# A two-layer graph block on one core: reciprocal degrees spread by identity products for every batch, five mask buffers, halves at both ends, new orders

## The chip, the cores and the metric

The kernel runs on one core of a Trainium2 chip. The metric is the time on the device of one execution, in microseconds (us), the median of several executions.

## The reference

For each of 16 batches: x is 512 x 128 (float32), adj 512 x 512 (int32, symmetric in this input, about 1.6% ones and ones on the diagonal).

```
h = relu(layernorm(x))
mask_aug   = adj == 1
mask_punct = (adj == 1) & (adj != 1)        # always empty
deg[r]     = max(sum_i masks[r][i, j], 1)
conv(h)    = h @ w_root + b + sum_r ((masks[r]^T @ h) / deg[r]) @ w_rel[r]
h = elu(conv1(h)); h = elu(conv2(h))
out = x + h
```

The first relation is empty, so it adds only a product with zeros. The second is one 512x512 mask per batch, used by both layers.

## The kernel before

**Numbers.** A value that goes through TensorE is split into a rounded high part (float32r) and the low rest, so that the products keep float32 accuracy. The mask is exact. An aggregation is therefore 4 + 4 matmuls of 512 columns (high, then low; K = 4 blocks of 128 nodes); a product with a weight is 2 + 1 (high by weights_hi and weights_lo, low by weights_hi).

**One batch, layer by layer.** VectorE takes statistics of x (bn_stats, bn_aggr), GpSimd makes 1/sqrt(var + eps) and the shift, ScalarE normalises to h0 and rounds it (h0_hi), GpSimd takes the rest (h0_lo). TensorE transposes h0 (`transpose_h0`, L300). VectorE makes the mask from adj in two halves (`make_mask`, L540). TensorE sums the degrees (`sum_degrees`, L284: the mask is the loaded operand, 16 loads of 128x128, each with one column of ones), VectorE clamps and inverts (L575, L582). Aggregation: `aggregate_hi` L236, `aggregate_lo` L242 into `agg_ps`; VectorE multiplies by the row of reciprocal degrees (`divide_by_degree`, L527); ScalarE rounds (L428), GpSimd takes the rest (L704). Weight products into `v_ps`: `root_hi`/`rel_hi` (L249), `root_lo`/`rel_lo` (L254). Then exp (ScalarE, L437), clip (L443), elu (VectorE, L569), a transpose on TensorE (h1: L307, h2: L314), for layer 1 a rounding (L394, L423) and rests (L517, L698), for layer 2 the subtraction from x (`add_x`, L587) and the store.

**The reciprocal degrees.** They come out as one value per partition and are needed as a row, the same on all 128 partitions. For the first two batches (`PROMPT = 2`) TensorE spreads them (`spread_first_rdeg`, L291: four transposes of a column broadcast to 128x128, against the identity) and ScalarE copies the result (L398). For batches 2 to 15 they go to DRAM (`save_rdeg`, L184) and come back broadcast over the partitions (`spread_rdeg`, L190), both from SP's queue.

**Order of the work.** Each engine has its own list, written out by hand for the first batches and then as a `step(s)` repeated to the end. Semaphores hold the engines together. A TensorE step holds, in this order, second-layer work on batch s-1, first-layer work on s+1, and the degree sum and h0 transpose of s+2. SP's step is: save, store of batch s-4, spread, load of adj s+3, load of x s+6. Buffers: 3 of adj, 4 of masks and reciprocal rows, 2 of nearly all else. PSUM has one bank each for agg and v of either layer, for h0T, h1, h2 and the degrees.

Of the kernel before, what the change touches and what calls it, by code (L numbers as in the profile page):

```python
# [9 lines left out]
ALU = mybir.AluOpType  # L10
# [6 lines left out]
def graph_block_kernel(nc, x, adj, w_rel1, w_root1, b1, w_rel2, w_root2, b2, out):  # L17
# [4 lines left out]
    ADJ, MASKS, TWO = 3, 4, 2  # L22

    PROMPT = 2
# [7 lines left out]
    rdeg_all = nc.dram_tensor("rdeg_all", [BATCHES, N], F32).ap()  # L32

    def has(b):
        return 0 <= b < BATCHES

    with ExitStack() as ctx:
# [50 lines left out]
        deg = sb("deg", [P, K], F32)  # L88
# [12 lines left out]
        adj_loaded = [sem(f"adj_loaded{i}") for i in range(ADJ)]  # L101
# [7 lines left out]
        rstd_done = sem("rstd_done")  # L109
        h0_done = sem("h0_done")  # L110
        h0_hi_done = sem("h0_hi_done")
# [27 lines left out]
        rdeg_saved = [sem(f"rdeg_saved{i}") for i in range(TWO)]  # L139
        rdeg_row_loaded = [sem(f"rdeg_row_loaded{i}") for i in range(MASKS)]  # L140
# [13 lines left out]
        def transfers(b, buffers):  # L154

            return len(range(b, PROMPT - 1, -buffers))

# [3 lines left out]
        def _(sp):  # L161
# [16 lines left out]
            def store(b):  # L178
                wait(sp, out_done, b + 1)
                sp.dma_start(out_rows[b], out_sb[b % TWO][:]).then_inc(out_stored[b % TWO], 16)  # L180

            def save_rdeg(b):
                sp.wait_ge(rdeg_done, b + 1)
                sp.dma_start(rdeg_all[b].rearrange("(q c) -> q c", c=K), rdeg[b % TWO][:]  # L184
                             ).then_inc(rdeg_saved[b % TWO], 16)

            def spread_rdeg(b):
                sp.wait_ge(rdeg_saved[b % TWO], 16 * transfers(b, TWO))
                wait(sp, n_done[1], b - MASKS + 1)
                sp.dma_start(rdeg_row[b % MASKS][:], rdeg_all[b:b + 1, :].to_broadcast([P, N])  # L190
                             ).then_inc(rdeg_row_loaded[b % MASKS], 16)

            def step(s):
                if PROMPT <= s < BATCHES:
                    save_rdeg(s)
                if has(s - 4):
                    store(s - 4)
                if PROMPT <= s < BATCHES:
                    spread_rdeg(s)
                if has(s + 3):  # L200
                    load_adj(s + 3)
                if has(s + 6):
                    load_x(s + 6)

            load_x(0)
            load_adj(0)
            load_x(1)
            load_weights(0)
            load_adj(1)
            load_weights(1)  # L210
            load_x(2)
            load_x(3)
            load_adj(2)
            load_x(4)
            load_x(5)
            for s in range(BATCHES + 4):
                step(s)
            for i in range(TWO):
                sp.wait_ge(out_stored[i], 16 * BATCHES // TWO)

        @block.tensor
        def _(pe):
# [8 lines left out]
            def aggregate_hi(layer, b, h_hi, h_hi_done):  # L231
                wait(pe, n_done[layer], b)
                pe.wait_ge(h_hi_done, b + 1)
                pe.wait_ge(mask_done, b + 1)
                for k in range(K):
                    nc.tensor.matmul(agg_ps[layer][:], h_hi[b % TWO][:, k, :], mask[b % MASKS][:, k, :],  # L236
                                     start=(k == 0), stop=False)

            def aggregate_lo(layer, b, h_lo, h_lo_done):
                pe.wait_ge(h_lo_done, b + 1)  # L240
                for k in range(K):
                    mm = nc.tensor.matmul(agg_ps[layer][:], h_lo[b % TWO][:, k, :], mask[b % MASKS][:, k, :],  # L242
                                          start=False, stop=(k == K - 1))
                mm.then_inc(agg_done[layer], 1)

            def times_hi(layer, which, hT_hi, hT_hi_done, b):
                pe.wait_ge(hT_hi_done, b + 1)
                for w in (weights_hi, weights_lo):
                    nc.tensor.matmul(v_ps[layer][:], w[:, layer, which - REL, :], hT_hi[b % TWO][:],  # L249
                                     start=(which == ROOT and w is weights_hi), stop=False)  # L250

            def times_lo(layer, which, hT_lo, hT_lo_done, b):
                pe.wait_ge(hT_lo_done, b + 1)
                return nc.tensor.matmul(v_ps[layer][:], weights_hi[:, layer, which - REL, :], hT_lo[b % TWO][:],  # L254
                                        start=False, stop=(which == REL))

            def root_hi(layer, b, hT_hi, hT_hi_done):
# [4 lines left out]
                wait(pe, h_done[layer], b)  # L262
                times_hi(layer, ROOT, hT_hi, hT_hi_done, b)

            def root_lo(layer, b, hT_lo, hT_lo_done):
                times_lo(layer, ROOT, hT_lo, hT_lo_done, b)

            def rel_hi(layer, b):
                times_hi(layer, REL, nT_hi[layer], n_hi_done[layer], b)
# [47 lines left out]
            def step(s):  # L317
                if has(s - 1):
                    aggregate_hi(1, s - 1, minus_h1_hi, h1_hi_done)
                if has(s):  # L320
                    rel_lo(0, s)
# [440 lines left out]
```

## Time and profile before

| | us |
|---|---|
| median of 3 runs | 167.23 |
| lowest and highest | 166.89, 168.27 |
| the profiled execution, its time | 168.52 |
| its span | 166.7 |
| TensorE busy | 148.7 |
| ScalarE, GpSimd, VectorE busy | 122.5, 116.9, 115.6 |

The span runs from the first to the last instruction or transfer in the trace; the time of the same execution is 1.8 us longer. Busy times of TensorE are partly modelled: a matmul is shown as long as it is in the pipeline, so the distance from one start to the next, or the length of a block in the chain of waits, tells more than the mean of one.

### The profile page before, as it was taken

The page shows a single profiled execution, that of the slowest core. Times are in us where ns is not written, and L with a number is a line of the kernel's source. Part 1 is how long each engine was busy: PE and PEld are TensorE (multiplying, and loading weights), DVE is VectorE, ACT ScalarE, POOL GpSimd, SP SyncE. Part 2 cuts the span into 40 slices and gives each one's busy share as a digit, 9 for nine tenths or more (in the row PEclk, how much of TensorE's full clock was granted, in tenths as well). Part 3 has the DMA queues.
Part 4 walks back from the last instruction along what each step waited for, and adds up shares of the span by engine and source line. Part 5 has one row for each costly group of instructions (what it writes and reads, how often), then busy time and mean ns, then how long its engine had stood idle before and what let it go on. Part 6 is the DMA issues. An engine that isn't in the chain of part 4 may idle for free.

```text
span 166.7 us, 3144 instructions
## 1 busy us (share of the span) xinstructions
PE 148.7 (89%) x908; PEld 120.9 (73%) x908; DVE 115.6 (69%) x307; ACT 122.5 (73%) x230; POOL 116.9 (70%) x141
## 2 busy tenths in 40 slices
PE   0089989999999999899999999999999999998931
PEld 0087867878888868688888888888887879875610
DVE  1366849969678779587877778797978675655631
ACT  3346968798878879587978788797978784876530
POOL 2371996997979777696979797979797937465320
PEclk9999999999999999999999999999999999999985
DMA  4999992949877487959596979564866060402222
GB/s 162 290 339 351 351 349 51 310 68 238 181 178 255 110 273 107 324 114 272 151 244 191 188 238 191 176 187 155 148 237 125 1 128 1 109 23 63 63 63 63
DMA packets 30513, 29.46 MB, mean 177 GB/s; under 512 B 3360, under 2 KB 20512, under 8 KB 30496
## 3 DMA queue, kind: packets, MB, share of 16 engines
q1 hardware_dynamic: 30496, 29.26, 64.1%
q8 instruction: 7, 0.11, 0.4%
q14 instruction: 10, 0.08, 0.2%
HBM read 25.04 MB, written 4.22 MB: 176 GB/s over the span
## 4 chain that ended last, share of the span: by engine, by line
PE 75%; DMA 11%; issue 4%; DVE 3%; POOL 3%; ACT 2%; POOLq 1%; SPq 0%; DVEq 0%; ACTq 0%
PE agg_ps_l L236 16%; PE agg_ps_l L242 15%; PE v_ps_l L249 15%; PE deg_ps L284 9%; PE v_ps_l L254 8%; PE h0T_ps L300 4%; DMA adj_in<-in_adj_dram 4%; PE minus_h_ps L314 4%; DMA rdeg_all<-rdeg 3%; PE minus_h_ps L307 3%; DMA rdeg_row<-rdeg_all 3%; POOL minus_h1T_lo L698 2%; POOL nT_lo_l L704 1%; PE deg_ps L291 1%; ACT expT_l L437 1%
## 5 line engine op out<-in xcount | busy, mean ns | idle before, releaser
L704 POOL TENSOR_TENSOR nT_lo_l<-nT_l,nT_hi_l 128x512 fp32r<-128x512 f32 x32 | 45.4, 1417 | 27.8 <-ACT nT_hi_l L428 26.7
L406 ACT ACTIVATE h<-x_all,shift,rstd 128x128 f32<-128x128 f32 x64 | 26.3, 484 | 5.4 <-POOL shift L686 5.4
L527 DVE TENSOR_TENSOR nT_l<-agg_ps_l,rdeg_row 128x512 f32<-128x512 f32 x32 | 22.0, 688 | 11.1 <-DMA rdeg_row<-rdeg_all 8.8
L437 ACT ACTIVATE expT_l<-v_ps_l,bias 128x512 f32<-128x512 f32 x32 | 22.0, 686 | 7.9 <-PE v_ps_l L254 7.7
L428 ACT ACTIVATE nT_hi_l<-nT_l 128x512 fp32r<-128x512 f32 x32 | 20.2, 630 | 8.5 <-DVE nT_l L527 8.4
L284 PEld LDWEIGHTS deg_ps<-ones,mask 128*128 128x128 bf16 x256 | 16.8, 167 | 12.9 <-DVE mask L540 9.4
L284 PE MATMUL deg_ps<-ones,mask 128*128 128x1 bf16 x256 | 18.1, 200 | 8.8 <-DVE mask L540 8.8
L540 DVE TENSOR_SCALAR mask<-adj_in 128x1024 fp32r<-128x1024 int32 x32 | 23.0, 725 | 2.7 <-DMA adj_in<-in_adj_dram 2.6
L569 DVE SCALAR_TENSOR_TENSOR minus_h2T<-v_ps_l,bias,expT_l 128x512 f32<-128x512 f32 x16 | 12.0, 751 | 17.3 <-ACT expT_l L443 17.3
L692 POOL TENSOR_TENSOR h_lo<-h,h_hi 128x512 fp32r<-128x512 f32 x16 | 20.7, 1291 | 2.4 <-ACT h_hi L413 2.4
L698 POOL TENSOR_TENSOR minus_h1T_lo<-minus_h1T,minus_h1T_hi 128x512 fp32r<-128x512 f32 x16 | 20.7, 1296 | 2.0 <-ACT minus_h1T_hi L423 1.4
L443 ACT ACTIVATE expT_l<-expT_l 128x512 f32<-128x512 f32 x32 | 20.3, 634 | 1.0
L682 POOL TENSOR_TENSOR rstd<-var_eps,minus_half 128x4 f32<-128x4 f32 x16 | 20.4, 1273 | 0.0
L236 PE MATMUL agg_ps_l<-mask,h_hi 128*128 128x512 f32 x64 | 18.8, 417 | 1.2 <-DVE nT_l L527 1.2
L242 PE MATMUL agg_ps_l<-mask,h_lo 128*128 128x512 f32 x64 | 17.8, 400 | 0.0
L236 PE MATMUL agg_ps_l<-mask,minus_h_hi 128*128 128x512 f32 x64 | 17.5, 396 | 0.0
L242 PE MATMUL agg_ps_l<-mask,minus_h_lo 128*128 128x512 f32 x64 | 17.5, 395 | 0.0
L394 ACT ACTIVATE minus_h_hi<-minus_h_ps 128x512 fp32r<-128x512 f32 x16 | 9.6, 600 | 10.3 <-PE minus_h_ps L307 10.3
L549 DVE BATCH_NORM_STATS2 block_stats<-x_all 128x6 f32<-128x128 f32 x64 | 13.8, 278 | 3.6 <-DMA x_all<-in_x_dram 3.6
L236 PEld LDWEIGHTS agg_ps_l<-mask,h_hi 128*128 128x128 f32 x64 | 12.2, 197 | 4.8 <-DVE nT_l L527 2.2
L242 PEld LDWEIGHTS agg_ps_l<-mask,h_lo 128*128 128x128 f32 x64 | 12.5, 195 | 3.1
L249 PE MATMUL v_ps_l<-nT_hi_l,weights_hi 128*128 128x512 f32 x32 | 14.3, 446 | 0.0
(60 smaller groups left out, 284.5 us busy)
## 6 DMA issues: line engine op xcount, KB each, us to landing
adj_in<-in_adj_dram SPq DMA_DIRECT2D x16, 1024.0 KB, 7.6
x_all<-in_x_dram SPq DMA_DIRECT2D x16, 256.0 KB, 7.7
out_dram<-out_sb SPq DMA_DIRECT2D x16, 256.0 KB, 2.6
rdeg_row<-rdeg_all SPq DMA_DIRECT2D x14, 256.0 KB, 5.0
weights<-in_L_gnn_w_rel_dram SPq DMA_DIRECT2D x2, 128.0 KB, 6.5
rdeg_all<-rdeg SPq DMA_DIRECT2D x14, 2.0 KB, 4.3
weights<-in_L_gnn_w_root_dram SPq DMA_DIRECT2D x2, 64.0 KB, 6.2
bias_in<-in_L_gnn_b_dram SPq DMA_DIRECT2D x2, 0.5 KB, 5.9
```

What stands on the lines that cost most here:

```text
L236: nc.tensor.matmul(agg_ps[layer][:], h_hi[b % TWO][:, k, :], mask[b % MASKS][:, k, :], start=(k == 0), stop=False)
L242: mm = nc.tensor.matmul(agg_ps[layer][:], h_lo[b % TWO][:, k, :], mask[b % MASKS][:, k, :], start=False, stop=(k == K - 1))
L249: nc.tensor.matmul(v_ps[layer][:], w[:, layer, which - REL, :], hT_hi[b % TWO][:], start=(which == ROOT and w is weights_hi), stop=False)
L284: mm = nc.tensor.matmul(deg_ps[:, c:c + 1], halves[:, k, c, :, 1], ones[:], start=(k == 0), stop=(k == K - 1))
L406: a = nc.scalar.activation(h0[b % TWO][:, k, :], x_block(b, k), ACT.Relu, bias=shift[b % TWO][:, k:k + 1], scale=rstd[b % TWO][:, k:k + 1])
L437: nc.scalar.activation(expT[layer][:], v_ps[layer][:], ACT.Exp, bias=bias[:, layer:layer + 1], scale=(1.0, -1.0)[layer]).then_inc(exp_done ...
L527: nc.vector.tensor_tensor(nT[layer][b % TWO][:], agg_ps[layer][:], rdeg_row[b % MASKS][:], ALU.mult).then_inc(n_done[layer], 1)
L540: ts = nc.vector.tensor_scalar(mask[b % MASKS][:, ks, :], adj_in[b % ADJ][:, ks, :], 1.0, None, ALU.is_equal)
L682: nc.gpsimd.tensor_tensor(rstd[b % TWO][:], var_eps[b % TWO][:], minus_half[:], ALU.pow).then_inc(pow_done, 1)
L692: nc.gpsimd.tensor_tensor(h0_lo[b % TWO][:], h0[b % TWO][:], h0_hi[b % TWO][:].bitcast(F32), ALU.subtract).then_inc(h0_lo_done, 1)
L698: nc.gpsimd.tensor_tensor(minus_h1T_lo[b % TWO][:], minus_h1T[b % TWO][:], minus_h1T_hi[b % TWO][:].bitcast(F32), ALU.subtract).then_inc(h ...
L704: nc.gpsimd.tensor_tensor(nT_lo[layer][b % TWO][:], nT[layer][b % TWO][:], nT_hi[layer][b % TWO][:].bitcast(F32), ALU.subtract).then_inc(n ...
```

## The change

- Reciprocal degrees of every batch are spread by identity products on TensorE and copied by ScalarE. The trip through DRAM is gone, and so is PROMPT. The copy is now contiguous, because the degree sum takes its columns in order (`c * P` to `(c + 1) * P`) and no longer every fourth.
- Adjacency is loaded in halves with a semaphore each, and `mask_done` counts halves. Masks and reciprocal rows have five buffers, `deg` two. VectorE makes both halves of mask s at the head of step s.
- The first batch: normalising, rounding and the first high aggregation in halves. Before the first sum TensorE makes 28 transposes of the identity (`raise_clock`).
- The last batch: the second layer in column halves, the second half in the banks of layer 1; the last rest of n is on VectorE (`rest_last_n`); the output is stored in halves.
- All lists are new: prologue, step and the last three batches are written out anew on each engine.

```diff
-    ADJ, MASKS, TWO = 3, 4, 2
-    PROMPT = 2
+    ADJ, MASKS, TWO = 3, 5, 2
...
-            def load_adj(b):
-                wait(sp, mask_done, b - ADJ + 1)
-                sp.dma_start(adj_in[b % ADJ][:], adj_rows[b]).then_inc(adj_loaded[b % ADJ], 16)
+            def load_adj(b, half):
+                wait(sp, mask_done, 2 * (b - ADJ + 1))
+                sp.dma_start(adj_in[b % ADJ][:, blocks(half), :], adj_rows[b][:, blocks(half), :]
+                             ).then_inc(adj_loaded[b % ADJ][half], 16)
...
-            def save_rdeg(b):
-            def spread_rdeg(b):          # both on SP, through DRAM
...
+            def raise_clock():
+                pe.wait_ge(constants_set, 1)
+                for i in range(28):
+                    nc.tensor.transpose(deg_ps[:, i % K * P:(i % K + 1) * P], ident[:], ident[:])
...
             def sum_degrees(b):
-                wait(pe, deg_done, b)
-                wait(pe, rdeg_row_done, min(b, PROMPT))
-                halves = mask[b % MASKS][:].bitcast(BF16).rearrange("p k (q c t) -> p k c q t", c=K, t=2)
+                wait(pe, rdeg_row_done, b)
+                halves = mask[b % MASKS][:].bitcast(BF16).rearrange("p k (j t) -> p k j t", t=2)
                 for c in range(K):
                     for k in range(K):
-                        mm = nc.tensor.matmul(deg_ps[:, c:c + 1], halves[:, k, c, :, 1], ones[:],
+                        mm = nc.tensor.matmul(deg_ps[:, c:c + 1], halves[:, k, c * P:(c + 1) * P, 1], ones[:],
...
-            def spread_first_rdeg(b):
+            def spread_rdeg(b):
                 pe.wait_ge(rdeg_done, b + 1)
                 for c in range(K):
                     mm = nc.tensor.transpose(deg_ps[:, c * P:(c + 1) * P],
                                              rdeg[b % TWO][:, c:c + 1].to_broadcast([P, P]), ident[:])
...
+            def copy_rdeg(b):
+                act.wait_ge(rdeg_spread, b + 1)
+                wait(act, n_done[1], b - MASKS + 1)
+                nc.scalar.activation(rdeg_row[b % MASKS][:], deg_ps[:], ACT.Copy).then_inc(rdeg_row_done, 1)
...
+            def rest_last_n(half):
+                dve.wait_ge(n_hi_done[1], upto(LAST, half))
...
             def step(s):                 # VectorE
+                make_mask(s, 0)
+                make_mask(s, 1)
+                divide_by_degree(1, s - 4)
+                rest_h0T(s - 1)
+                minus_elu(1, s - 5, minus_h2T)
+                rest_h1(s - 3)
+                add_x(s - 6)
+                divide_by_degree(0, s - 1)
+                minus_elu(0, s - 2, minus_h1T)
+                statistics(s + 4)
+                clamp_degree(s)
+                invert_degree(s)
+                mean_and_variance(s + 3)
...
             def step(s):                 # ScalarE
+                copy_rdeg(s)
+                round_n(1, s - 3)
+                round_h1(s - 2)
+                round_h0(s + 1)
+                exp(0, s - 1)
+                clip_exp(0, s - 1)
+                round_n(0, s)
+                round_h0T(s + 1)
+                normalise(s + 2)
+                round_h1T(s - 1)
+                exp(1, s - 3)
+                clip_exp(1, s - 3)
```

TensorE, one step in the middle, before: from a degree sum (`mask3`) to the middle of the step; `minus_h2`, `minus_h1` are the transposes of the second and first layer, `l0` and `l1` the layers, the last number the buffer.

```order
L284 MATMUL deg_ps<-ones,mask3 128x1 x16
L300 MATMUL h0T_ps<-ident,h01 128x128 x4
L314 MATMUL minus_h2_ps<-ident,minus_h2T1 128x128 x4
L307 MATMUL minus_h1_ps<-ident,minus_h1T1 128x128 x4
L249 MATMUL v_ps_l1<-nT_hi_l1_0,weights_hi 128x512
L249 MATMUL v_ps_l1<-nT_hi_l1_0,weights_lo 128x512
L249 MATMUL v_ps_l0<-h0T_hi0,weights_hi 128x512
L249 MATMUL v_ps_l0<-h0T_hi0,weights_lo 128x512
L236 MATMUL agg_ps_l0<-mask3,h0_hi1 128x512 x4
```

The same engine after, the part of a step around the new spread (`deg_ps<-ident,rdeg1`).

```order
L305 MATMUL agg_ps_l1<-mask4,minus_h1_lo0 128x512 x4
L344 MATMUL v_ps_l1<-nT_lo_l1_1,weights_hi 128x512
L322 MATMUL v_ps_l0<-h0T_hi0,weights_hi 128x512
L322 MATMUL v_ps_l0<-h0T_hi0,weights_lo 128x512
L363 MATMUL deg_ps<-ident,rdeg1 128x128 x4
L390 MATMUL minus_h2_ps<-ident,minus_h2T0 128x128 x4
L379 MATMUL minus_h1_ps<-ident,minus_h1T1 128x128 x4
L329 MATMUL v_ps_l0<-h0T_lo0,weights_hi 128x512
L337 MATMUL v_ps_l0<-nT_hi_l0_0,weights_hi 128x512
L337 MATMUL v_ps_l0<-nT_hi_l0_0,weights_lo 128x512
L305 MATMUL agg_ps_l0<-mask2,h0_lo1 128x512 x4
```

The two transposes no longer follow the degree sum at once; they stand late in the step, behind a third block of the same size, the spread.

TensorE at the end of the program, before: from the last low aggregation on.

```order
L242 MATMUL agg_ps_l1<-mask3,minus_h1_lo1 128x512 x4
L249 MATMUL v_ps_l1<-minus_h1T_hi1,weights_hi 128x512
L249 MATMUL v_ps_l1<-minus_h1T_hi1,weights_lo 128x512
L254 MATMUL v_ps_l1<-minus_h1T_lo1,weights_hi 128x512
L314 MATMUL minus_h2_ps<-ident,minus_h2T0 128x128 x4
L249 MATMUL v_ps_l1<-nT_hi_l1_1,weights_hi 128x512
L249 MATMUL v_ps_l1<-nT_hi_l1_1,weights_lo 128x512
L254 MATMUL v_ps_l1<-nT_lo_l1_1,weights_hi 128x512
L314 MATMUL minus_h2_ps<-ident,minus_h2T1 128x128 x4
```

The same place after; 128x256 are halves, the second in the banks `agg_ps_l0` and `v_ps_l0`.

```order
L305 MATMUL agg_ps_l1<-mask0,minus_h1_lo1 128x256 x4
L305 MATMUL agg_ps_l0<-mask0,minus_h1_lo1 128x256 x4
L322 MATMUL v_ps_l1<-minus_h1T_hi1,weights_hi 128x256
L322 MATMUL v_ps_l1<-minus_h1T_hi1,weights_lo 128x256
L329 MATMUL v_ps_l1<-minus_h1T_lo1,weights_hi 128x256
...
L344 MATMUL v_ps_l1<-nT_lo_l1_1,weights_hi 128x256
...
L390 MATMUL minus_h2_ps<-ident,minus_h2T0 128x128 x4
L344 MATMUL v_ps_l0<-nT_lo_l1_1,weights_hi 128x256
L390 MATMUL minus_h2_ps<-ident,minus_h2T1 128x128 x2
```

Each product of the last batch is now two of half the columns, and batch 14's transpose stands between the last two low products.

## Rows read from the trace of the kernel before

**Rows 1.** The page, busy time of TensorE, its share and instructions.

```profile
PE 148.7 (89%) x908; PEld 120.9 (73%) x908; DVE 115.6 (69%) x307; ACT 122.5 (73%) x230; POOL 116.9 (70%) x141
```

**Rows 2.** Busy time by window: one middle step, and the end; length, then each engine.

```profile
102.03:110.88 8.85, 8.85 (x57) 7.42 (x56) 7.08 (x20) 7.37 (x15) 7.38 (x8) 1.00 0.62 191
...
156.30:166.70 10.40, 3.80 (x15) 2.18 (x14) 3.24 (x5) 1.95 (x3) 1.28 (x1) 0.73 0.25 76
```

**Rows 3.** Chain of waits in a middle step: start, length, what.

```profile
102.20 0.98 PE deg_ps L284 x16
103.17 0.50 PE h0T_ps L300 x4
103.67 0.44 PE minus_h_ps L314 x4
...
105.48 0.93 PE agg_ps_l L236 x4
...
111.04 0.97 PE deg_ps L284 x16
```

**Rows 4.** Waits between 102.03 and 110.88, by engine: total, times, longest.

```profile
ACT nT_hi_l L428 <- DVE nT_l L527: 0.7, 2, 0.4
ACT minus_h_hi L394 <- PE minus_h_ps L307: 0.6, 1, 0.6
ACT expT_l L437 <- PE v_ps_l L254: 0.5, 1, 0.5
...
DVE minus_h2T L569 <- ACT expT_l L443: 1.1, 1, 1.1
DVE nT_l L527 <- DMA rdeg_row<-rdeg_all: 0.4, 1, 0.4
...
POOL nT_lo_l L704 <- ACT nT_hi_l L428: 1.3, 2, 1.0
```

**Rows 5.** Chain of waits at the start.

```profile
8.82 1.13 PE deg_ps L284 x16
9.95 0.96 PE h0T_ps L300 x4
...
12.08 1.71 PE agg_ps_l L236 x4
...
17.74 0.94 PE agg_ps_l L236 x4
...
21.43 0.44 PE h0T_ps L300 x4
...
29.87 0.98 PE deg_ps L284 x16
```

**Rows 6.** Chain of waits around the reciprocal degrees.

```profile
56.19 0.98 PE deg_ps L284 x16
57.60 5.75 DMA rdeg_all<-rdeg
63.37 5.58 DMA rdeg_row<-rdeg_all
...
75.62 0.97 PE deg_ps L284 x16
```

**Rows 7.** Timeline, the loads of two degree sums: start, length, what.

```profile
8.81 1.05 PEld L284 LDWEIGHTS deg_ps<-ones,mask 128*128 128x128 bf16 x16 [8.81 <-DVE mask L540]
...
102.03 1.05 PEld L284 LDWEIGHTS deg_ps<-ones,mask 128*128 128x128 bf16 x16 [0.26 <-issue]
```

**Rows 8.** Timeline of the end: last aggregation, last subtraction.

```profile
155.40 1.09 PE L242 MATMUL agg_ps_l<-mask,minus_h_lo 128*128 128x512 f32 x4
...
163.36 0.69 DVE L587 TENSOR_TENSOR out_sb<-x_all,minus_h_ps 128x512 f32<-128x512 f32 x1 [1.21 <-PE minus_h_ps L314]
```

**Rows 9.** Groups by form: busy, mean ns, idle before.

```profile
L398 ACT ACTIVATE rdeg_row<-deg_ps 128x512 f32<-128x512 f32 x2 | 1.2, 592 | 0.3 <-PE deg_ps L291 0.3
...
L575 DVE TENSOR_SCALAR deg<-deg_ps 128x4 f32<-128x4 f32 x16 | 2.6, 162 | 4.3 <-PE deg_ps L284 4.3
```

More of the change, by code:

```diff
@@ L193, in step, with store @@
[L193 to L203, printed above, removed]
+            def store(b, half=None):
+                sp.wait_ge(out_done, upto(b, half))
+                sp.dma_start(out_rows[b][:, blocks(half), :], out_sb[b % TWO][:, blocks(half), :]
+                             ).then_inc(out_stored[b % TWO], 16)
@@ L233, in aggregate_hi @@
+            def aggregate_hi(layer, b, h_hi, h_hi_done, half=None):
+                bank = agg_ps[0] if half == 1 else agg_ps[layer]
+                if half == 1:
+                    pe.wait_ge(n_done[0], b + 1)
+                else:
+                    wait(pe, n_done[layer], b)
                 pe.wait_ge(h_hi_done, b + 1)
-                pe.wait_ge(mask_done, b + 1)
+                pe.wait_ge(mask_done, 2 * (b + 1))
+                c = columns(half)
                 for k in range(K):
-                    nc.tensor.matmul(agg_ps[layer][:], h_hi[b % TWO][:, k, :], mask[b % MASKS][:, k, :],
+                    nc.tensor.matmul(bank[:, c], h_hi[b % TWO][:, k, :], mask[b % MASKS][:, k, c],
@@ L257, in root_hi @@
-            def root_hi(layer, b, hT_hi, hT_hi_done):
+            def root_hi(layer, b, hT_hi, hT_hi_done, half=None):
                 if b == 0:
@@ L261, in root_hi @@
                         pe.wait_ge(bias_done, 2)
[L262 to L269, printed above, removed]
-            def rel_lo(layer, b):
-                times_lo(layer, REL, nT_lo[layer], n_lo_done[layer], b).then_inc(linear_done[layer], 1)
+                bank = v_ps[0] if half == 1 else v_ps[layer]
@@ new lines, in root_hi, with root_lo @@
+                if half == 1:
+                    pe.wait_ge(h_done[0], b + 1)
+                else:
+                    wait(pe, h_done[layer], b)
+                pe.wait_ge(hT_hi_done, b + 1)
+                c = columns(half)
+                for w in (weights_hi, weights_lo):
+                    nc.tensor.matmul(bank[:, c], w[:, layer, ROOT - REL, :], hT_hi[b % TWO][:, c],
+                                     start=(w is weights_hi), stop=False)
+            def root_lo(layer, b, hT_lo, hT_lo_done, half=None):
+                bank = v_ps[0] if half == 1 else v_ps[layer]
+                pe.wait_ge(hT_lo_done, b + 1)
+                c = columns(half)
+                nc.tensor.matmul(bank[:, c], weights_hi[:, layer, ROOT - REL, :], hT_lo[b % TWO][:, c],
+                                 start=False, stop=False)
@@ new lines, in rel_hi, with rel_lo @@
+            def rel_hi(layer, b, half=None):
+                bank = v_ps[0] if half == 1 else v_ps[layer]
+                pe.wait_ge(n_hi_done[layer], upto(b, half))
+                c = columns(half)
+                for w in (weights_hi, weights_lo):
+                    nc.tensor.matmul(bank[:, c], w[:, layer, 0, :], nT_hi[layer][b % TWO][:, c],
+                                     start=False, stop=False)
+            def rel_lo(layer, b, half=None):
+                bank = v_ps[0] if half == 1 else v_ps[layer]
+                pe.wait_ge(n_lo_done[layer], upto(b, half))
+                c = columns(half)
+                nc.tensor.matmul(bank[:, c], weights_hi[:, layer, 0, :], nT_lo[layer][b % TWO][:, c],
+                                 start=False, stop=True).then_inc(linear_done[layer], 1)
@@ new lines, in _ @@
+            make_mask(6, 1)
+            divide_by_degree(1, 2)
+            rest_h0T(5)
+            minus_elu(1, 1, minus_h2T)
+            rest_h1(3)
+            divide_by_degree(0, 5)
+            minus_elu(0, 4, minus_h1T)
+            add_x(0)
+            statistics(10)
+            clamp_degree(6)
+            invert_degree(6)
+            mean_and_variance(9)
+            for s in range(7, 10):
+                step(s)
+            make_mask(10, 0)
+            make_mask(10, 1)
+            divide_by_degree(1, 6)
```

747 lines of the change are left out of this document (537 added, 210 removed).

## The prediction

> **What bounds the kernel now.** I read the page's busy shares first: TensorE is busy 89% of the span, well above the others [rows 1]. Then one step in the middle, 102.03 to 110.88 us: TensorE 8.85 us of 8.85, the others 7.1 to 7.4 us [rows 2]. The chain of waits says the same: from one degree sum (102.20) to the next (111.04) only TensorE pieces follow each other, 8.84 us a step [rows 3]. In the waits of that step ScalarE idles 1.8 us, GpSimd 1.3 us, VectorE at least 1.5 us, each waiting for others [rows 4]. So the middle is TensorE-bound with slack elsewhere, and an instruction added to TensorE there costs its full length.
>
> The step adds up: 16 aggregation matmuls are 4 x 0.93 (the row at 105.48 is four of them) = 3.72; 12 weight matmuls at the same 0.233 each = 2.80; degree sum 0.97; three blocks of transposes 0.50, 0.44, 0.44; together 8.87 against 8.84 measured [rows 3]. 16 batches are 142 us of a 166.7 us span. The other 25 us are the start, a stall, and the end:
> - Start: the first degree sum begins at 8.8 us behind the 1 MB adjacency load; the fourth (batch 3) at 29.87 [rows 5], the piece before it ending at about 29.7. Work done between at middle-of-kernel prices: 3 degree sums 2.9, 3 blocks of h0 transposes 1.5, 2 spreads 0.9, 4 whole aggregations 7.4, 15 weight matmuls 3.5, one h1 transpose 0.4, small ones 0.2: 16.9 us in 20.9. Of the 4.0 lost, 2.1 is slow matmuls: four aggregation matmuls take 1.71 at 12.08 and 0.94 at 17.74, four transposes 0.96 at 9.95 and 0.44 at 21.43 [rows 5], and the same excess on the first spread and the first two low-part matmuls (0.78 + 0.52 + 0.5 + 0.3). These are the durations of the 1.2 GHz level, on an engine that had done nothing before. The remaining 1.9 are waits.
> - Stall: batch 5's and batch 6's reciprocal degrees go out to DRAM and back by two DMAs of 5.7 and 5.6 us. The chain goes through them at 57.60 and 63.37; two steps from 56.19 to 75.62 take 19.43 where 17.69 would do: 1.7 us [rows 6].
> - End: the last aggregation starts at 155.40 and lasts 0.93; its result is ready at 156.33. The last subtraction ends at 164.05, the span at 166.7, so 10.4 us follow the last aggregation [rows 8], TensorE at a granted 0.73 there and mostly idle [rows 2].
>
> **The change, part by part**, against the span of 166.7 (the profiled execution itself took 168.52; the median of the runs is 167.23, and I carry the difference in span over to it).
>
> *Spread by identity products for all batches.* Fourteen batches gain four 128x128 transposes on TensorE. A block of four costs 0.44 in the middle [rows 3]. 14 x 0.44 = **+6.2 us**, all on the bound; nothing hides it. The bounds per block are 0.41 (a warm spread of before, 16.62 to the next start) and 0.50 (the h0 block): 5.7 to 7.0. ScalarE gains 14 copies of 0.59 [rows 9]: its 7.05 occupied us per step become about 7.65 of a step of 9.29, so it still idles. If that cover went, each copy would cost its 0.59.
>
> *The DRAM round trip goes.* The 1.7 us stall goes, **-1.7**. What is late next in its place is the spread itself: it waits on the reciprocal, which in VectorE's queue stands behind the layer-0 elu. Worked through a step (t = 0 at the degree sum): rel_lo(0, s-2) ends at 1.70; exp and clip 0.2 + 0.7 + 0.65; elu until 4.0; statistics 0.86; clamp and reciprocal until 5.3. The spread's turn comes at 6.4, after 9 blocks of TensorE work. So 1.1 us of slack, cost 0. Behind the waiting spread would stand both transposes and all root and rel products, and ScalarE's copy waits for it. The other new handovers have over 1 us of slack by the same walk: a sum of 13 blocks stands between the exp of layer 0 and the h1 transpose that needs it. SP loses 28 DMAs and issues 16 more adjacency halves; a load still waits for the mask three batches back, which is over two steps ahead of need. Masks a batch earlier in VectorE's step, a fifth buffer and loads a step ahead buy slack where VectorE never held TensorE up: 0. The column order of the degree sum changes no count: 16 loads and 16 one-column matmuls, 0.
>
> Row and rule differ there. The degree sum reads mask columns 16 bytes apart before and 4 bytes apart after. Its 16 loads take 1.05 us at 8.81, while array work runs at 1.2 GHz durations, and 1.05 us again at 102.03 [rows 7]: some 0.06 a pair, whatever the clock. The Trainium skill (page "SBUF — State Buffer", on SBUF cachelines) says that an access that leaves the 16-byte line pays a penalty; by that the old reads pay at every column and the new ones at one in four, so the sum would be cheaper. No row here has another stride, so this stays a rival below.
>
> *Start.* The first adjacency comes in halves, so the first half mask (0.65) is made while the second half lands: first sum at 8.2, **-0.6**. 28 transposes of the identity run from about 1.7 (when the identity is set): if the engine is at 2.4 GHz from 8.2 on, the 2.1 us go, **-2.1**. Waits: the second spread waits about 1.3 us, as its reciprocal stands on VectorE behind a divide and two masks (until 16.5); the sum of batch 3 waits about 1 us, as VectorE makes mask 3 after three extra statistics (until 27.8). 2.3 of waits in place of 1.9: **+0.4**. The fourth sum thus starts at about 27.8, not 29.7 (with one spread more done). Start together **-2.3**; the bounds are 0 on the clock's 2.1, and a further 1 us of waits either way.
>
> The Trainium skill ("TensorE: Matmul & The Clock Gate", Part 4) says that transposes do not count as engine activity for raising the clock. By it the 28 do nothing and -2.1 becomes 0.
>
> *End.* I walked the new TensorE list from the end of step 13 with the row durations: 34.6 us of work. Up to the last aggregation it stalls about 1.0 in all (low part of batch 14's second layer behind GpSimd's 1.3 us rest), where before lost about 1.5. After the last aggregation, before took 10.4. After: elu of batch 14 must free the bank first, the root product starts 0.45 later; then half-width pieces. A half costs (0.69 - 0.16)/2 + 0.16 = 0.42 on VectorE and about as much on ScalarE, from the full divide and the 128x4 row [rows 9]. Two divides and roundings overlap, the rest is taken on VectorE (0.42) in place of GpSimd (1.3), rel_lo of the first half ends at 1.9; two exps and two clips until 3.7; two elus behind add_x(14) until 4.4; transposes 0.4, second subtraction until 5.4; the last store lands 2.5 later (2.65 before). 7.9 against 10.4. **End: -3.0**; bounds -1.5 (a halved piece costs nearly a whole) to -4.5 (no stall at all up to the aggregation, and the full rate afterwards).
>
> Sum: 6.2 - 1.7 - 2.3 - 3.0 = **-0.8**: span 165.9, median **166.4 us**.
>
> **The rivals.**
> 1. *The new handovers cost nothing anywhere.* For: TensorE had no idle time in the middle of before, and the new list keeps layer 2 up to five batches behind, with more work to put between. Against: at both ends there are few batches to choose from. The 2.3 us of waits at the start and 1.0 + 0.45 at the end would halve, and the spreads would cost 0.41: -1.9 - 0.4: **164.1**.
> 2. *The degree sum gets cheaper with its columns 4 bytes apart.* If a load and its matmul cost 0.045 in place of 0.06, 16 x 16 x 0.015 = 3.8 us go: **162.6**. For: the 1.05 is the same at both rates, so it is not the array that sets it. Against: it may as well be the issue of two instructions. (The SBUF page of the Trainium skill, above, speaks for it.)
> 3. *The clock does not rise early.* The 28 transposes end at about 8.4 at 0.24 each, and the 2.1 us of slow matmuls come back: **168.5**. For: no row shows transposes alone raising it. Against: in before it was up some 4.8 us after the first sum, in a stretch in which half the pieces were transposes. (By the skill's Part 4, this one.)
> 4. *The spread waits in every step* — the slower side. Place: spread(s) on TensorE behind the reciprocal on VectorE, behind elu, clip and exp of layer 0. Price: each us by which the exp starts later than 1.1 us after the walk's 1.9 is a us per step. ScalarE's queue holds copy, three roundings and the rest before that exp; with waits of 0.5 each on two of them it would be 1.5 late: 0.4 x 8 to 10 steps, +3.5 to +4: **170**. Against: ScalarE has 1.6 us of idle time per step to catch up with. It decides from 1.1 us of lateness on.
>
> **How the numbers follow.** A measurement of this kernel tells about 1% from no change, 1.7 us: faster is below 165.6, slower above 168.9. Forecast 0.45 (0.10 of it below 165.6; its own range 165 to 168); rival 1: 0.14, rival 2: 0.11, both faster; rival 3: 0.15, of which 0.03 above 168.9; rival 4: 0.15, of which 0.13 above. Faster 0.10 + 0.14 + 0.11 = 0.35; slower 0.03 + 0.13 = 0.16; within 1%: 0.49. The range leaves out most of rivals 2 and 4: 163.5 to 169.0.
>
> **What would show it.** Right: steps in the middle of 9.28 us with only TensorE pieces in the chain; no DMA piece between 10 us and the end; the first sum at 8.2 followed by 0.44 transposes; the fourth sum near 27.8; 8 us from the last aggregation to the end. Wrong: a wait of the spread on VectorE's reciprocal in the middle (rival 4); 16 degree loads well below 1.05 us, steps under 9.0 (rival 2); aggregation blocks of 1.7 us after the first sum (rival 3); fourth sum at 26.5 or before (rival 1). The size most likely off is the end, which rests on a long walk.

## The result and the profile after

The changed kernel takes 162.72 us (median of 4 runs, 161.97 to 162.80) against 167.75 for the kernel before in the same series: ratio 0.971, 95% interval 0.964 to 0.977. The forecast was 166.4 with a range down to 163.5: the direction that was thought likeliest (no change to be told) was wrong, and the time lies below the range. The span of the profiled execution fell from 166.7 to 160.9 us, where the forecast span was 165.9. The miss is 5.0 us in span and 3.7 us in the median, because the prediction took its difference off the median of 167.23, while the profiled execution of before was a longer one (168.52).

The page of the changed kernel, busy times, then TensorE's granted clock in 40 slices:

```profile
PE 151.3 (94%) x1006; PEld 123.2 (77%) x1006; DVE 119.0 (74%) x312; ACT 127.6 (79%) x248; POOL 118.2 (73%) x140
...
PEclk9977999999999999999999999999999999999999
```

TensorE is busier than in [rows 1], in a shorter span. The clock row has something new: two slices at 0.7, between 8 and 16 us.

The chain of waits through one middle step of the changed kernel (start, length, what), to lay beside [rows 3]:

```profile
102.03 0.40 PE deg_ps L356 x16
102.42 0.49 PE h0T_ps L372 x4
...
103.61 0.93 PE agg_ps_l L297 x4
...
107.79 0.44 PE deg_ps L363 x4
108.23 0.44 PE minus_h_ps L390 x4
108.67 0.44 PE minus_h_ps L379 x4
```

The new spread (L363) costs the 0.44 that was forecast. No other piece grew, and no piece is a DMA or a wait. But the degree sum takes 0.40 where it took 0.98, so the step is 8.70 us (102.03 to 110.73), not 9.28. The group of the degree sum's loads, by form (busy, mean ns, idle before); the first is of the run with the old columns (the first experiment below):

```profile
L356 PEld LDWEIGHTS deg_ps<-ones,mask 128*128 128x128 bf16 x256 | 16.9, 167 | 5.4 <-issue 3.7 <-DVE mask L805 1.7
```

and the second of the changed kernel:

```profile
L356 PEld LDWEIGHTS deg_ps<-ones,mask 128*128 128x128 bf16 x256 | 7.5, 97 | 5.4 <-issue 3.3 <-DVE mask L804 2.0
```

A load takes 97 ns instead of 167. A sum takes 0.57 to 0.58 us less on the chain. Over 16 batches that is 16 x 0.57 = 9.1 us of TensorE work, where the forecast had 0.

Now the start, by windows (length, then TensorE and its loads, VectorE, ScalarE, GpSimd, then the granted clock, DMA share, GB/s):

```profile
1.70:7.55 5.85, 5.85 (x28) 5.61 (x28) 1.95 (x9) 0.98 (x4) 2.04 (x4) 1.00 0.94 288
8.77:10.38 1.61, 1.45 (x24) 1.21 (x25) 1.37 (x10) 0.58 (x2) 0.95 (x1) 1.00 1.05 395
10.38:14.12 3.74, 3.74 (x14) 2.87 (x12) 2.44 (x7) 2.22 (x6) 3.42 (x6) 0.54 1.07 371
```

and the timeline of TensorE there:

```profile
1.69 5.85 PE L274 MATMUL deg_ps<-ident 128*128 128x128 f32 x28 [1.69 <-POOL ident L1058]
8.77 0.56 PE L356 MATMUL deg_ps<-ones,mask 128*128 128x1 bf16 x16 [1.22 <-DVE mask L804]
9.18 0.64 PE L372 MATMUL h0T_ps<-ident,h 128*128 128x128 f32 x4
...
10.38 2.02 PE L284 MATMUL agg_ps_l<-mask,h_hi 128*128 128x512 f32 x4
...
27.86 0.56 PE L356 MATMUL deg_ps<-ones,mask 128*128 128x1 bf16 x16
```

The clock is up before any aggregation ran: the four h0 transposes at 9.18 are shown at 0.64 us, as at 28 us and later, where the run without the 28 transposes (experiment 6) shows 1.09 for them. The granted-clock column doesn't show this rise: it reads 1.00 from 1.70 to 7.55, where 28 transposes take 5.85 us, 0.21 each, against 0.11 each in the middle (0.44 for four). So ahead of the first recorded fall the durations are the witness, not the column. TensorE then idles 1.2 us for the first mask, and between 10.38 and 14.12 the granted clock is 0.54, near the 1.2 GHz level: the high part of the first aggregation takes 1.8 us (10.38 to 12.20). The fourth sum begins at 27.86. The forecast had said 27.8, with three dearer sums in it.

At the end, the last low aggregation and what follows:

```profile
152.15 1.10 PE L305 MATMUL agg_ps_l<-mask,minus_h_lo 128*128 128x256 f32 x8
...
157.21 0.91 PE L390 MATMUL minus_h_ps<-ident,minus_h2T 128*128 128x128 f32 x4 [1.06 <-DVE minus_h2T L832]
```

A block of four aggregation matmuls of 512 columns, or eight of 256, takes 0.93 on the chain, so the aggregation ends at 152.15 + 0.93 = 153.08, and 7.8 us follow it (forecast 7.9, before 10.4 [rows 8]).

**Where the difference of 5.0 us between forecast and measured span sits.** The forecast puts the fourth sum at 27.8 and 7.9 us behind the last aggregation, which leaves 130.2 of its 165.9 us for the stretch between. The prediction doesn't divide that stretch; the kernel's list at the prediction's prices gives 96.9 us to the end of step 13 and 33.3 from there to the end of the last aggregation. "Cheaper sums" below are 0.57 us each.

| stretch | forecast | with cheaper sums | measured | lost |
|---|---|---|---|---|
| to the fourth sum (3 sums) | 27.8 | 26.1 | 27.86 | +1.7 |
| to the end of step 13, at 119.27 (11 sums) | 96.9 | 90.6 | 91.4 | +0.8 |
| to the end of the last aggregation (2 sums) | 33.3 | 32.2 | 33.8 | +1.6 |
| behind it | 7.9 | 7.9 | 7.8 | 0 |

The sums give -9.1, the losses +4.1: together -5.0, the whole difference.

### The profile page after: what moved, and what is told of

Its sections match the earlier page's. It is cut to its first block, busy times and chain, and to the rows that moved or that the text cites. A ratio compares the mean times of both kernels' runs of the same rounds, so it can differ in the third digit from the quotient of the medians.

```text
span 160.9 us, 3357 instructions
## 1 busy us (share of the span) xinstructions
PE 151.3 (94%) x1006; PEld 123.2 (77%) x1006; DVE 119.0 (74%) x312; ACT 127.6 (79%) x248; POOL 118.2 (73%) x140
## 4 chain that ended last, share of the span: by engine, by line
PE 48%; POOL 20%; issue 15%; ACT 7%; DVE 5%; DMA 2%; POOLq 0%; DVEq 0%
PE agg_ps_l L297 10%; PE agg_ps_l L305 10%; POOL nT_lo_l L1091 7%; PE v_ps_l L337 5%; PE v_ps_l L322 5%; POOL rstd L1069 5%; POOL h_lo L1079 3%; PE v_ps_l L344 3%; PE minus_h_ps L390 3%; PE h0T_ps L372 3%; POOL minus_h1T_lo L1085 3%; PE v_ps_l L329 3%; PE deg_ps L363 2%; PE minus_h_ps L379 2%; PE deg_ps L356 2%
## 5 line engine op out<-in xcount | busy, mean ns | idle before, releaser
L625 ACT ACTIVATE expT_l<-v_ps_l,bias 128x512 f32<-128x512 f32 (+1 forms) x33 | 22.1, 669 | 7.8 <-PE v_ps_l L344 7.6
L615 ACT ACTIVATE nT_hi_l<-nT_l 128x512 fp32r<-128x512 f32 (+1 forms) x33 | 20.0, 609 | 5.1 <-DVE nT_l L785 5.1
L785 DVE TENSOR_TENSOR nT_l<-agg_ps_l,rdeg_row 128x512 f32<-128x512 f32 (+1 forms) x33 | 21.9, 667 | 2.8 <-PE agg_ps_l L305 2.7
L632 ACT ACTIVATE expT_l<-expT_l 128x512 f32<-128x512 f32 (+1 forms) x33 | 20.4, 619 | 1.1
L832 DVE SCALAR_TENSOR_TENSOR minus_h2T<-v_ps_l,bias,expT_l 128x512 f32<-128x512 f32 (+1 forms) x17 | 12.2, 716 | 10.1 <-ACT expT_l L632 10.1
L297 PE MATMUL agg_ps_l<-mask,minus_h_hi 128*128 128x512 f32 (+1 forms) x68 | 17.6, 383 | 0.0
L305 PE MATMUL agg_ps_l<-mask,minus_h_lo 128*128 128x512 f32 (+1 forms) x68 | 17.6, 382 | 0.0
L832 DVE SCALAR_TENSOR_TENSOR minus_h1T<-v_ps_l,minus_bias,expT_l 128x512 f32<-128x512 f32 x16 | 11.9, 746 | 6.5 <-ACT expT_l L632 6.5
L297 PEld LDWEIGHTS agg_ps_l<-mask,minus_h_hi 128*128 128x128 f32 x68 | 12.2, 188 | 3.0 <-issue 0.4
L344 PE MATMUL v_ps_l<-nT_lo_l,weights_hi 128*128 128x512 f32 (+1 forms) x33 | 13.9, 423 | 0.3 <-POOL nT_lo_l L1091 0.3
```

Source lines behind the costliest of these rows:

```text
L297: nc.tensor.matmul(bank[:, c], h_hi[b % TWO][:, k, :], mask[b % MASKS][:, k, c], start=(k == 0), stop=False)
L305: mm = nc.tensor.matmul(bank[:, c], h_lo[b % TWO][:, k, :], mask[b % MASKS][:, k, c], start=False, stop=(k == K - 1))
L625: nc.scalar.activation(expT[layer][:, c], (v_ps[0] if half == 1 else v_ps[layer])[:, c], ACT.Exp, bias=bias[:, layer:layer + 1], scale=(1. ...
L632: nc.scalar.activation(expT[layer][:, c], expT[layer][:, c], ACT.Relu, bias=1.0, scale=-1.0).then_inc(clipped_done[layer], 1)
L785: nc.vector.tensor_tensor(nT[layer][b % TWO][:, c], (agg_ps[0] if half == 1 else agg_ps[layer])[:, c], rdeg_row[b % MASKS][:, c], ALU.mult ...
L832: nc.vector.scalar_tensor_tensor(minus_hT[b % TWO][:, c], (v_ps[0] if half == 1 else v_ps[layer])[:, c], minus_bias[:] if layer == 0 else ...
```

## The experiments

Ratios are to the kernel before in the same series. Its medians in the five series lie between 167.75 and 168.89, so a difference of less than about 1 us between runs of different series says little. L numbers are lines of the kernel of that run.

### 1. Old columns in the new kernel

```diff
-halves = ....rearrange("p k (j t) -> p k j t", t=2);  halves[:, k, c * P:(c + 1) * P, 1]
+halves = ....rearrange("p k (q c t) -> p k c q t", c=K, t=2);  halves[:, k, c, :, 1]
```

> The changed kernel with the degree sum's columns 16 bytes apart again, as before (the copy of the spread row puts them in order). Theory 1 (the stride sets the price of a load): 16 loads take 1.05 us again, the middle step is 8.70 + 0.57 = 9.27 us, the time rises by 16 x 0.57 = 9.1, to about 171.5 us, 2 to 3% over the kernel before. Theory 2 (the loads are cheaper because of their new place in the order): 16 loads stay at 0.47 and the time within 1 us of 162.7.

Measured: 170.56 us, ratio 1.012 (1.003 to 1.021), span 167.9. The chain has the sums

```profile
97.77 0.98 PE deg_ps L356 x16
104.14 0.44 PE deg_ps L363 x4
107.08 0.98 PE deg_ps L356 x16
```

a step of 9.31. The stride sets the price of a load; the place in the order doesn't, for the order here is that of the changed kernel. Without its new columns the change would have been a little slower than the kernel before. The rise is 7.0 us in the spans of the profiled runs and 7.8 between the medians of two series, not the full 9.1. The spans show where the rest stays: up to the fourth sum (28.14 against 27.86) three dearer sums cost only 0.3 of their 1.7 us; from there to the end of step 13 (at 125.53) eleven cost 6.0 of 6.3; from there to the last aggregation two cost 0.8 of 1.1. At the start TensorE waits for loads and masks in either case.

### 2. New columns in the old kernel

The same edit the other way round in the kernel before. The row of reciprocal degrees isn't put back in order, so its values stand at other nodes; the work is the same.

> The kernel before with the degree sum's columns 4 bytes apart and nothing else; the row of reciprocal degrees is then not put back in order, so its values stand at other nodes. Theory 1 (stride): 16 loads 0.47 us, step 8.85 - 0.57 = 8.28 unless the trip of the reciprocals through DRAM then holds TensorE up; time between 158 (all of 9.1 gained) and 163 (the trip sets some steps). Theory 2 (order): loads stay 1.05 us, time 167 to 168.

Measured: 168.16 us (median of 10 runs, 165.99 to 170.67), ratio 1.001 (0.995 to 1.007). The loads are at 97 ns, and nothing is gained. The chain between 45 and 104 us shows where it went; this profiled run was the shortest of the ten (165.99 us):

```profile
49.47 4.29 DMA rdeg_all<-rdeg
53.77 4.95 DMA rdeg_row<-rdeg_all
...
66.53 5.18 DMA rdeg_all<-rdeg
71.73 4.76 DMA rdeg_row<-rdeg_all
...
84.30 4.34 DMA rdeg_all<-rdeg
88.65 5.39 DMA rdeg_row<-rdeg_all
```

The trip of the reciprocals through DRAM, 9 to 10 us, enters the chain in every second step. In the kernel before it had cost one stall [rows 6]. Theory 1 was right on the loads and wrong on the time: its whole range, 158 to 163, was missed, because the trip took all of the gain and not part of it. The shorter sum is worth nothing here without the spread on TensorE, so the worth of one change alone told nothing of the two together. Why the longer steps of before hid the trip and the shorter ones don't, no run shows by itself.

### 3 and 4. Spread for all batches in the old orders, without and with the new columns

```diff
-    PROMPT = 2
+    PROMPT = 16
...
+                    spread_first_rdeg(s + 2)     # TensorE, after root_hi(0, s + 1)
+                    copy_first_rdeg(s)           # ScalarE, after round_h1T(s - 2)
```

> The kernel before (columns 16 bytes apart, its own orders) with the spread by identity products for all batches. Theory 1 (the prediction's sum for these two parts): 14 x 0.44 = 6.2 us more, the 1.7 us stall gone: step 9.28 us, time +4.5, about 2.7% slower than before. Theory 2 (the trip through DRAM cost more than 1.7 in other executions): less than +3. Theory 3 (the old orders have no place for the spread): a wait on the reciprocal or on the copy in each step, time +7 or more.

Measured: 172.70 us, ratio 1.025 (1.016 to 1.033), step 9.28:

```profile
67.55 0.98 PE deg_ps L284 x16
...
70.83 0.44 PE deg_ps L291 x4
...
76.84 0.97 PE deg_ps L284 x16
```

The step is theory 1's to the number: an addition to a bound engine costs its length, and the old orders had room for the handover. The time rose by 3.9 us where 4.5 was expected (interval 2.7 to 5.6), so the worth of the removed trip, 1.7, fits but isn't measured to better than 1 us.

> The same, with the columns 4 bytes apart: spread and columns together in the old orders, without the halves, the fifth buffer and the transposes ahead. Theory 1 (each part is worth its own price on TensorE): step 8.70 us, 9.1 us below the run before, 2.7% faster than the kernel before; what is then left to 162.7 is the worth of orders and ends, 1 us or so. Theory 2 (the new orders are needed once TensorE has less to do, because ScalarE or VectorE then sets the step): step above 8.9 us with waits on them, time 166 or more.

Measured: 167.46 us (165.42 to 168.44), ratio 0.985 (0.972 to 0.997), span 165.8:

```profile
67.76 0.40 PE deg_ps L284 x16
...
70.44 0.44 PE deg_ps L291 x4
...
76.46 0.40 PE deg_ps L284 x16
```

The step is 8.70, so the old orders reach the new kernel's step; theory 2 (another engine sets it) fell, though the time is within the 166 it had named. Of the expected 9.1 us 5.2 appeared. In the profiled run TensorE waited 3.1 us for the mask of batch 2 at 19.9, behind its load:

```profile
19.91 0.59 PE L284 MATMUL deg_ps<-ones,mask 128*128 128x1 bf16 x16 [3.06 <-DVE mask L547]
```

Behind that idle time the granted clock is 0.50 from 20.5 to 24.0 us, without a gap on TensorE. The fourth sum begins at 32.76, 2.5 us later than in the run before (30.27) although its three sums are 1.7 cheaper: 4.2 us are lost in the start. From there to the end it gains 7.6 us on that run, where 13 sums x 0.57 = 7.4 were due. So in the profiled runs the missing 4 us are all in the start. The spread of its four times (3 us) fits a start that hangs on when loads land; one trace doesn't show it for all.

From this kernel to the changed one it is 4.7 us between medians of different series (4.4 to the run with 44 transposes below, of the same series). In the two profiled runs it is 4.9 us of span, and all of it lies before the fourth sum (32.76 against 27.86). From there to the end of the last aggregation the changed kernel takes 2.1 us longer (125.2 against 123.1), and behind it 2.1 less (7.8 against 9.9). So the new orders near the end cost about what the halves give back; how much of the start is the loads in halves, the sequence or luck of the loads stays open.

### 5. The distance between columns

Three runs measure the load alone: 8 bytes apart (on the mask, the copy puts the row in order), 2 and 32 bytes apart (from a constant, so these two leave the true degrees out).

```diff
+halves = ....rearrange("p k (h q c t) -> p k h c q t", h=2, c=2, t=2);  halves[:, k, c // 2, c % 2, :, 1]   # 8 bytes
+flat[:, c * P:(c + 1) * P]      # 2 bytes, bf16 constant
+flat[:, :, k * K + c]           # 32 bytes, bf16 constant [P, P, 16]
```

> The changed kernel with the columns 8 bytes apart, between the 4 of now and the 16 of before. If the price goes with the number of columns in a 16-byte line (4, 2, 1): a step between 0.47 and 1.05 us or all of the gain kept at 2 columns a line. Line rule with 2 enough: 16 loads 0.47 us, time 162.7. Price growing evenly with the stride: 0.47 + 0.58 x 4/12 = 0.66 us, time +3. Only the 4-byte step cheap: 1.05 us, time +9.

> The changed kernel with the degree sum's loads from a contiguous bf16 constant (2 bytes apart) in place of the mask; it leaves the true degrees out. Line rule (number of columns in 16 bytes): at 8 columns a line no dearer than at 4, 0.40 us a block or a little less. If the distance itself sets the price: well below 0.40, 0.35 or less.

> The changed kernel with the degree sum's loads from a bf16 constant at 32 bytes a column (one column in every second 16-byte line); it leaves the true degrees out. If the price is that of a 16-byte line per column, a block costs the 0.98 us of 16 bytes. If it goes on growing with the distance, clearly more, 1.5 us or above.

| bytes between columns | columns in 16 bytes | us for 16 loads and products (chain) | time, us |
|---|---|---|---|
| 2 | 8 | 0.39 | 162.94 (one run) |
| 4 | 4 | 0.40 | 162.72 |
| 8 | 2 | 0.53 | 164.28 |
| 16 | 1 | 0.98 | 170.56 |
| 32 | 1 (every second line) | 0.99 | 173.39 (one run) |

Two lines of the groups by form, at 8 and at 32 bytes:

```profile
L356 PEld LDWEIGHTS deg_ps<-ones,mask 128*128 128x128 bf16 x256 | 9.8, 118 | 6.9 <-DVE mask L805 3.5 <-issue 3.4
```

```profile
L357 PEld LDWEIGHTS deg_ps<-ones,flat 128*128 128x128 bf16 x256 | 17.1, 162 | 7.0 <-issue 4.0 <-DVE mask L805 3.0
```

The price doesn't grow from 16 to 32 bytes, and from 4 to 2 it falls by 0.01 at most. In between it follows how many columns share 16 bytes; that the unit is 16 bytes is inferred from these five points, of which only the one at 8 bytes lies between the flat ends. The time of the 32-byte run can't be compared: its fourth sum begins 3.4 us later than at 16 bytes (31.70 against 28.30 in the chains), so the difference arises in the start. GpSimd first fills a constant of 4 KB a partition there (1.8 us); whether that delays the rest isn't shown.

The Trainium skill (page "SBUF — State Buffer", on SBUF cachelines) says that a 16-byte line is read at full rate if at least two accesses hit it. The trace agrees on the line, and nearly on the rest: two hits cost 0.53, four 0.40, so at two hits a third of the cheapest price still comes on top.

### 6. The transposes ahead

```diff
-            raise_clock()
```

> The changed kernel without the 28 transposes ahead of the first sum. Theory 1 (they raise the clock, but it falls again at 10.4 us because TensorE then idled from 7.5 to 8.8): without them the pieces from 8.8 to about 13 are slow throughout, the fourth sum starts 0.5 to 1 us later than 27.9, time +0.5 to +1. Theory 2 (they only put a fall of the clock into 10.4 to 14.1 that would not be there): same or up to 1 us faster.

Measured: 163.20 us (162.71 to 163.52) against 162.72: 0.5 more, hardly to be told apart. Its fourth sum begins at 28.26, 0.40 later than in the changed kernel; its first sum could start only at 9.15, 0.38 later, because its mask came later. So the later mask alone accounts for it.

```diff
-                for i in range(28):
+                for i in range(44):
```

> The changed kernel with 44 transposes ahead in place of 28, so that TensorE is busy until the first sum. Theory 1 (the clock fell at 10.4 us because of the idle 1.2 us before the first sum): aggregation blocks of 0.93 us from the start, clock 1.00 between 10.4 and 14.1, fourth sum up to 1 us earlier, time -0.5 to -1.5. Theory 2 (it falls for another reason: what runs from 8.8 to 10.4, a degree sum and transposes): clock again at one half from about 10.4, time the same.

Measured: 163.03 us. The transposes themselves show the clock rise: from 1.7 to 4.7 us TensorE starts 5 to 7 of them a microsecond, from 4.7 on 11. The mask came late in the profiled run (9.29), TensorE idled 1.2 us again, and the clock fell again:

```profile
10.40:14.00 3.60, 3.48 (x13) 2.96 (x14) 2.22 (x8) 2.80 (x7) 2.55 (x6) 0.63 1.07 374
```

The next run had the same 44 transposes, and the mask was ready at 8.72, 0.24 us after them. There the clock held:

```profile
10.40:14.00 3.60, 2.88 (x29) 2.11 (x27) 2.28 (x7) 2.05 (x5) 3.44 (x6) 1.00 1.08 371
...
8.72 0.55 PE L356 MATMUL deg_ps<-ones,mask 128*128 128x1 bf16 x16 [0.24 <-DVE mask L804]
...
10.42 1.17 PE L284 MATMUL agg_ps_l<-mask,h_hi 128*128 128x512 f32 x4
...
17.13 0.63 PE L363 MATMUL deg_ps<-ident,rdeg 128*128 128x128 f32 x4
```

The first aggregation is done at 12.5 and not at 14.1, then TensorE waits for masks and weights, and the second spread starts at 17.13, as in the changed kernel (17.11); the fourth sum at 27.89 (27.86). So in this pair the clock at the start is worth nothing; the second spread comes at the same time with and without the slow blocks.

That the idle time before the first sum decides whether the clock falls would fit these three profiles. A fourth speaks against it: the run of experiment 8, with the same start as the changed kernel, idled 2.6 us and kept the full rate through the first aggregation.

```profile
8.98 0.55 PE L355 MATMUL deg_ps<-ones,mask 128*128 128x1 bf16 x16 [2.60 <-DVE mask L793]
...
10.66 1.17 PE L283 MATMUL agg_ps_l<-mask,h_hi 128*128 128x512 f32 x4
```

Its fourth sum begins at 28.38, no earlier either. So the length of the gap doesn't decide alone, theory 1 isn't shown, and what makes the clock fall at 10.4 us stays open.

### 7. The exp ahead of the normalising, near the end

```diff
             round_h1T(11)
-            normalise(14)
             exp(1, 9)
             clip_exp(1, 9)
+            normalise(14)
```

> The run with 44 transposes, and in ScalarE's list at the end the exp and clip of batch 9's second layer ahead of normalising batch 14. In the changed kernel TensorE waited 0.9 us there (root_hi(1, 10) behind the elu of batch 9). If that wait is on the path, the last aggregation ends 0.5 to 0.9 us earlier relative to the end of step 13 and the time falls by as much against the run with 44 alone; if the next stalls absorb it, within 0.3.

Measured: 163.14 us, against 163.03 with 44 transposes alone: nothing. The wait of 0.7 us for the elu of batch 9 went, and one of 1.0 us stands behind the next two products:

```profile
121.49 1.18 PE L297 MATMUL agg_ps_l<-mask,minus_h_hi 128*128 128x512 f32 x4 [1.00 <-issue]
```

The aggregation now waits for the rounding of h1 (L567), which stands in ScalarE's list behind the normalising and ends at 121.4 in that trace. From the end of step 13 to the end of the last aggregation it is 33.8 us in both.

### 8. The last batch whole

```diff
-            minus_elu(1, LAST, minus_h2T, 0)
-            minus_elu(1, LAST, minus_h2T, 1)
+            minus_elu(1, LAST, minus_h2T)
```

and so for each step of that batch's second layer.

> The changed kernel with the second layer of the last batch in whole columns (rest still on VectorE), the output stored whole. The prediction's walk gave 7.9 us after the last aggregation, and that was measured (7.8). With whole pieces: divide 0.7, rounding 0.65, rest 0.7, product 0.4, exp 0.7, clip 0.65, elu 0.75, transpose 0.5, subtraction 0.7, store 2.65, and the wait for the elu of batch 14: about 9.0, so +1.1. Rival (halves only move waits around): within 0.5.

Measured: 165.06 us, 2.0 more than the run with 44 transposes of the same series (163.03), where 1.1 was expected. In its timeline

```profile
152.59 1.09 PE L304 MATMUL agg_ps_l<-mask,minus_h_lo 128*128 128x512 f32 x4
...
158.75 1.11 PE L389 MATMUL minus_h_ps<-ident,minus_h2T 128*128 128x128 f32 x4 [2.23 <-DVE minus_h2T L821]
```

9.9 us follow the last aggregation, not 7.8. Part of the excess over the expected 1.1 is the clock: TensorE idles 2.2 us ahead of the last transposes, and its clock falls in the last slices,

```profile
PEclk9999999999999999999999999999999999999985
```

so four transposes take 1.11 us where four took 0.60 at 154.84: half a microsecond, about half of the excess. In halves the idle time is 1.1 us and the granted clock over the end is 0.99:

```profile
151.00:160.90 9.90, 5.51 (x37) 4.39 (x37) 5.68 (x12) 3.84 (x8) 1.07 (x1) 0.99 0.27 79
```

### 9. Four buffers of masks

```diff
-    ADJ, MASKS, TWO = 3, 5, 2
+    ADJ, MASKS, TWO = 3, 4, 2
```

> The changed kernel with four buffers of masks and reciprocal rows in place of five. The prediction put the fifth at 0 because VectorE never held TensorE up: within 0.5 us of 162.7, step 8.70. Rival: mask s, now at the head of VectorE's step, needs the buffer of batch s-4, whose second layer is aggregated in the step before; then VectorE waits there, the mask comes late and the step grows by 0.5 us or more.

Measured: 164.50 us, +1.8, the step unchanged at 8.70. Its waits on VectorE:

```profile
DVE mask L804 <- PE agg_ps_l L305: 10.4, 9, 3.2
```

and on TensorE, where the orders change near the end:

```profile
118.00 0.50 PE L322 MATMUL v_ps_l<-h0T_hi,weights_hi 128*128 128x512 f32 x1 [1.28 <-DVE minus_h1T L832]
```

The rival's wait is there, but in the middle the step stays 8.70. In the last repeated step an elu is queued behind a mask that waits 3.2 us for its buffer, and TensorE waits 1.3 for the elu. That is the largest part of the 1.9 us of span; another 0.65 is a later fourth sum (28.51), of which no run says whether the buffers or the loads did it, and 0.4 came back afterwards. Neither theory's place was right.

## Why the prediction was wrong, point by point

- **The step that failed: "The column order of the degree sum changes no count: 16 loads and 16 one-column matmuls, 0."** Counting instructions was not enough; the same load cost 167 or 97 ns by the distance of its columns. Measured: -9.1 us on TensorE, 7 to 8 of them in the time (experiment 1). The prediction had the clue: the sum took 1.05 us at either clock [rows 7], so something other than the array set it. It listed the gain as rival 2 with a chance of 0.11, and priced it at 3.8 us, from a guessed 0.045 us for a load and its matmul; measured 0.025 (0.40 / 16). The rival's mechanism was right, its size 2.4 times too small and its chance too low. The range could not hold it: its lower end left this rival out, at a price that itself was too small.
- **Spread +6.2**: right (0.44 in each step; experiments 3 and 4).
- **The round trip -1.7**: fits experiment 3 for steps of this length, but the prediction didn't see that the trip would have eaten the gain of any shorter step (experiment 2).
- **Handovers in the middle, 0**: right. No spread waited there; rival 4 did not happen. Between the fourth sum and the end of step 13 0.8 us were lost, 0.5 of it in one wait of the h0 transposes for VectorE, between 30 and 49 us.
- **Clock at the start -2.1**: wrong. The transposes raise the clock, against rival 3's reason, but its sign did appear: aggregation blocks of 1.8 us after the first sum. And with the clock held the time stayed (experiment 6), so the term had nothing to give. That the fourth sum still came near 27.8 is luck: with the old columns it came at 28.14 although the clock fell there too (granted 0.62 between 10.4 and 14.0).
- **First sum at 8.2**: it began at 8.77, because VectorE could start the second half of the first mask only at 8.01, when its load had landed; a sum at 8.2 needed 7.5. In the profiled runs the first sum began anywhere from 8.4 to 9.4 us, so what the halves bring there can't be read from one profile.
- **End -3.0**: the part after the last aggregation right to 0.1; before it 2.6 us of waits (the 1.6 lost and the 1.0 planned) where the walk had 1.0.
- **Fifth buffer, 0**: wrong, 1.8 us between the medians; the wait that was seen, 1.3 us, stands in the last repeated step (experiment 9).

Without the columns the change comes out at 1.012 of the kernel before (1.003 to 1.021): the forecast for the rest, 0.995, was 1.7% too low. On the forecast's base of 167.23 that is 169.2 us, just above its range (169.0), so the column term wasn't the only miss. Against the walk that run lost 0.3 us up to the fourth sum, 0.5 to the end of step 13 and 1.3 from there to the last aggregation; the walk of the end before the last aggregation is the second step that was off.

## What to carry to other kernels

When an edit keeps the instructions and changes only how an operand is laid out, price the access, not the count: look for a duration in the trace that doesn't follow the clock or the size, and ask what sets it. On a bound engine each piece added or removed counts in full, as long as nothing just behind it is nearly as long; here a round trip of 9 to 11 us showed once in the chain with steps of 8.85 us, and in every second step once the sums were shorter. At the start and the end a wait or a slow stretch that was removed alone brought nothing in two experiments, because the next wait stood right behind it.

## What the runs showed of the hardware that was not expected

- 16 loads of 128 columns (bf16) with one-column products: 0.39 us at 2 bytes between columns, 0.40 at 4, 0.53 at 8, 0.98 at 16, 0.99 at 32.
- Transposes alone took TensorE from the 1.2 to the 2.4 GHz level: of 44 float32 transposes of 128x128, 5 to 7 start in each microsecond up to 4.7 us and 11 from there on, and the block of h0 transposes behind the 28 is shown at 0.64 us, where the run without them shows 1.09. The Trainium skill ("TensorE: Matmul & The Clock Gate", Part 4) says that they don't count for it; here the measurement decides against it.
- The granted clock was 0.54 in a stretch without idle time, 10.4 to 14.1 us, 1.6 us after a gap of 1.2 us. With a gap of 0.24 us it held, and with one of 2.6 us it held too (experiments 6 and 8).
- The granted-clock column read 1.00 over transposes that took 0.21 us each at the very start, twice their price in the middle.
